# First-quarter queries ahead of a cross attention, the other quarters beside its first batches, and last-key values loaded in parts

## The diff under test

The loads are put in another order: the first quarter of x, the last context rows and the value weights come first, the last-key values are stored and only their first part (16 batches) is loaded early; the other three parts go behind the reloads for batches 4 to 7. The first quarter is normalised, turned and projected alone, with the keys and values of batches 0 and 1 around it; batch 0 is scored, and then the other quarters go through banks 4 and 5, with the exponentials of batch 0 between them. The first half of the angles is computed after that, and the second half, with its two sines, at the end of the cross attention. The addition of the output bias to x is moved from in front of GpSimd's first step to behind each of its first four steps. Left out of the diff below are the declarations of semaphores, the renumbering of the later norms, the other arguments cut to the own quarter in finish_norm, and five small angle operations on DVE that move together.

```diff
...
-        def finish_norm(v, n):
+        def finish_norm(v, n, first=0, last=T):
             done = [LN_STEPS * n]
+            own = slice(first, last)
...
-        def root(a, n):
+        def root(a, n, first=0, last=T):
             a.wait_ge(ln_step, LN_STEPS * n + 7)
-            a.activation(std[:, :], var[:, :], ACT.Sqrt).then_inc(std_ready, 1)
+            a.activation(std[:, first:last], var[:, first:last], ACT.Sqrt).then_inc(std_ready, 1)
...
         def _(sp):
-            sp.dma_start(small[:, 0, :], bc(raw_delta.unsqueeze(0), [128, 16])).then_inc(in_rot, 16)
-            for dst, src in ((cpos, cos_pos), (spos, sin_pos), (BM, own_sequence)):
-                sp.dma_start(dst[:, :], src).then_inc(in_rot, 16)
-            for n in range(4):
+            def load_x(n):
                 sp.dma_start(X[:, 4 * n:4 * n + 4, :], x[512 * n:512 * n + 512, :].rearrange("(t p) d -> p t d", p=128)).then_inc(in_x[n], 16)
-            sp.dma_start(I128[:, :], ident).then_inc(in_ident, 16)
-            sp.dma_start(CL[:, :], ctx_last).then_inc(in_last, 16)
-            for dst, src in ((WqS, wq), (WkS, wk), (WvS, wv), (WoS, wo), (HM, head_mask)):
-                sp.dma_start(dst[:, :], src).then_inc(in_wqk, 16)
-            sp.dma_start(boB[:, :], bc(bo.unsqueeze(0), [128, D])).then_inc(in_wqk, 16)
             def load_ctx(k, j):
                 if not isinstance(k, int) or k >= 4:
                     sp.wait_ge(v_proj, k - 3)
                 sp.dma_start(CR[:, j, :], ctxT[:, bass.ds(k * S, S)]).then_inc(in_ctx[j], 16)
-            for j in range(4):
+            load_x(0)
+            sp.dma_start(CL[:, :], ctx_last).then_inc(in_last, 16)
+            sp.dma_start(WvS[:, :], wv).then_inc(in_last, 16)
+            sp.dma_start(I128[:, :], ident).then_inc(in_ident, 16)
+            for dst, src in ((WqS, wq), (WkS, wk), (HM, head_mask)):
+                sp.dma_start(dst[:, :], src).then_inc(in_wqk, 16)
+            load_ctx(0, 0)
+            load_x(1)
+            load_ctx(1, 1)
+            sp.wait_ge(vl_copied, 1)
+            sp.dma_start(v_last, VL[:, :]).then_inc(vl_stored, 16)
+            load_x(2)
+            load_x(3)
+            sp.wait_ge(vl_stored, 16)
+            def load_last(n):
+                own = v_last[16 * n:16 * n + 16, :].unsqueeze(0)
+                sp.dma_start(VLB[:, 16 * n:16 * n + 16, :], bc(own, [128, 16, D])).then_inc(in_vl[n], 16)
+            load_last(0)
+            sp.dma_start(BM[:, :], own_sequence).then_inc(in_rot, 16)
+            for j in range(2, 4):
                 load_ctx(j, j)
+            sp.dma_start(small[:, 0, :], bc(raw_delta.unsqueeze(0), [128, 16])).then_inc(in_rot, 16)
+            for dst, src in ((cpos, cos_pos), (spos, sin_pos)):
+                sp.dma_start(dst[:, :], src).then_inc(in_rot, 16)
+            sp.dma_start(boB[:, :], bc(bo.unsqueeze(0), [128, D])).then_inc(in_wo, 16)
+            sp.dma_start(WoS[:, :], wo).then_inc(in_wo, 16)
             for dst, src in ((uqT[:, :, :], w_uqT), (ukT[:, :, :], w_ukT), (uvT[:, :, :], w_uvT), (woutS, w_out)):
                 sp.dma_start(dst, src).then_inc(in_attn, 16)
             sp.dma_start(WA[:, :, 1, :], w_qr).then_inc(wqr_in, 16)
             sp.dma_start(WQK[:, :, NH, :], w_kv.rearrange("p (c d) -> p c d", c=2)).then_inc(wqr_in, 16)
             sp.dma_start(WdqT[:, :], w_dqT).then_inc(wqr_in, 16)
-            sp.wait_ge(vl_copied, 1)
-            sp.dma_start(v_last, VL[:, :]).then_inc(vl_stored, 16)
-            sp.wait_ge(vl_stored, 16)
-            for n in range(4):
-                own = v_last[16 * n:16 * n + 16, :].unsqueeze(0)
-                sp.dma_start(VLB[:, 16 * n:16 * n + 16, :], bc(own, [128, 16, D])).then_inc(in_vl, 16)
             for j in range(4):
                 load_ctx(4 + j, j)
+            for n in range(1, 4):
+                load_last(n)
             sp.dma_start(GW[:, :], w_gate).then_inc(in_moe, 16)
             sp.dma_start(UW[:, :], w_up).then_inc(in_moe, 16)
             sp.dma_start(DW[:, :], w_down).then_inc(in_moe, 16)
...
-            g.wait_ge(in_wqk, 96)
+            g.wait_ge(in_wqk, 48)
+            g.wait_ge(q_scaled, 1)
+            for j in range(4):
+                mask_queries(j, j)
             g.wait_ge(in_rot, 64)
             for n in range(3):
                 g.tensor_tensor(CKB[:, n, :, 128:132], bc(BM[:, :].unsqueeze(1), [128, 2, 4]),
                                 bc(BM[:, :].unsqueeze(1), [128, 2, 4]), ALU.mult).then_inc(b["zeroed"], 1)
-            g.wait_ge(q_scaled, 1)
-            for j in range(4):
-                mask_queries(j, j)
-            g.wait_ge(ln_out, T)
-            for n in range(4):
+            def bias(n):
+                g.wait_ge(ln_out, 4 * n + 4)
                 s = slice(4 * n, 4 * n + 4)
                 g.tensor_tensor(X[:, s, :], X[:, s, :], bc(boB[:, :].unsqueeze(1), [128, 4, D]), ALU.add).then_inc(x_biased, 1)
-            g.wait_ge(q_scaled, 4)
-            g.wait_ge(in_vl, 64)
+            g.wait_ge(in_vl[0], 16)
+            g.wait_ge(in_wo, 32)
             for k in range(4):
                 step(k, k, 0)
+                bias(k)
+            g.wait_ge(q_scaled, 4)
+            for n in range(1, 4):
+                g.wait_ge(in_vl[n], 16)
             with g.Fori(1, T - 1) as i:
                 for j in range(4):
                     step(4 * i + j, j, i)
...
         def _(a):
-            a.wait_ge(in_rot, 64)
-            a.activation(small[:, 1, :], small[:, 0, :], ACT.Exp, scale=-1.0).then_inc(rot_act, 1)
-            a.wait_ge(rot_step, 5)
-            a.activation(small[:, 3, :], small[:, 2, :], ACT.Sin).then_inc(rot_act, 1)
-            a.activation(small[:, 5, :], small[:, 4, :], ACT.Sin).then_inc(rot_act, 1)
-            a.wait_ge(in_wqk, 96)
-            root(a, 0)
+            a.wait_ge(vl_proj, 1)
+            a.activation(VL[:, :], bank[6][0:B, 0:D], ACT.Copy).then_inc(vl_copied, 1)
+            root(a, 0, 0, 4)
             def normed_out(n):
                 a.wait_ge(ln_turned, n + 1)
-                a.activation(XLT[:, 512 * n:512 * n + 512], bank[n][:, :], ACT.Copy).then_inc(ln_copied, 1)
+                a.activation(XLT[:, 512 * n:512 * n + 512], bank[4][:, :], ACT.Copy).then_inc(ln_copied, 1)
             def scale_queries(n):
                 a.wait_ge(q_ready, n + 1)
-                a.activation(XL[:, 4 * n:4 * n + 4, :].rearrange("p t d -> p (t d)"), bank[n][:, :], ACT.Copy,
+                a.activation(XL[:, 4 * n:4 * n + 4, :].rearrange("p t d -> p (t d)"), bank[5][:, :], ACT.Copy,
                              scale=XD ** -0.5).then_inc(q_scaled, 1)
-            a.wait_ge(vl_proj, 1)
-            a.activation(VL[:, :], bank[6][0:B, 0:D], ACT.Copy).then_inc(vl_copied, 1)
-            normed_out(0)
-            for n in range(1, 4):
-                normed_out(n)
-                scale_queries(n - 1)
-            scale_queries(3)
...
+            normed_out(0)
+            scale_queries(0)
             for k in range(2):
                 k_copy(k, k)
                 v_copy(k, k)
+            root(a, 1, 4, T)
+            a.wait_ge(in_rot, 64)
+            a.activation(small[:, 1, :], small[:, 0, :], ACT.Exp, scale=-1.0).then_inc(rot_act, 1)
+            normed_out(1)
             exps(0, 0)
+            scale_queries(1)
+            for n in range(2, 4):
+                normed_out(n)
+                scale_queries(n)
             k_copy(2, 2)
             for k in range(4):
                 step(k, k)
...
+            a.wait_ge(rot_step, 5)
+            a.activation(small[:, 3, :], small[:, 2, :], ACT.Sin).then_inc(rot_act, 1)
+            a.activation(small[:, 5, :], small[:, 4, :], ACT.Sin).then_inc(rot_act, 1)
             a.wait_ge(absorbed, 3)
             a.activation(WQK[:, :, 0:NH, :].rearrange("p c h d -> p h c d"),
                          bank[0][:, :].rearrange("p (h c d) -> p h c d", h=NH, c=2), ACT.Copy).then_inc(absorbed_out, 1)
-            root(a, 1)
+            root(a, 2)
...
         def _(v):
-            v.wait_ge(in_rot, 64)
-            v.wait_ge(rot_act, 1)
-            sm = lambda n: small[:, n, :]
-            v.tensor_scalar(sm(1), sm(1), 1.0, None, ALU.add).then_inc(rot_step, 1)
...
-            for t in range(T):
-                if t % 4 == 0:
-                    v.wait_ge(in_x[t // 4], 16)
-                v.bn_stats(ST[:, t, :], X[:, t, :]).then_inc(x1_stats, 1)
+            def statistics(n):
+                v.wait_ge(in_x[n], 16)
+                for t in range(4 * n, 4 * n + 4):
+                    v.bn_stats(ST[:, t, :], X[:, t, :]).then_inc(x1_stats, 1)
+            def normalise_x(n):
+                for t in range(4 * n, 4 * n + 4):
+                    v.tensor_scalar(XL[:, t, :], X[:, t, :], mean[:, t:t + 1], rstd[:, t:t + 1], ALU.subtract, ALU.mult).then_inc(ln_out, 1)
+            statistics(0)
+            v.wait_ge(x1_stats, 4)
+            finish_norm(v, 0, 0, 4)
+            normalise_x(0)
```

(113 more changed lines are left out.)

## What the kernel has to compute

```python
# x: (64, 32, 128), ctx_1024: (64, 257, 128); 16 heads of 8
q = layernorm(x) @ Wq.T;  k = ctx @ Wk.T;  v = ctx @ Wv.T
attn = softmax(einsum('nqhd,nkhd->nhqk', q, k) / 8 ** 0.5)
x = x + einsum('nhqk,nkhd->nqhd', attn, v) @ Wo.T + bo
# the second layer's angles
theta = 1 / 10000 ** (2 * arange(16) / 32)
delta = -2 * pi * sigmoid(raw_delta)
angles = arange(32)[:, None] * theta + delta      # cos and sin of these rotate queries and keys
x = x + latent_attention(layernorm(x), angles)
x = x + top2_of_8_experts(layernorm(x))
```

## Baseline

| what | value |
|---|---|
| median of 3 runs | 564.31 us (563.33 to 565.19) |
| the profiled execution's own time | 566.38 us |
| span of that execution | 564.6 us |
| PE busy | 453.7 us (80% of the span) |
| DVE, ACT, POOL busy | 322.6, 318.2, 204.7 us |
| share of the chain that ended last | PE 71%, ACT 7%, DVE 5%, DMA 4%, issue 4% |
| loads of CR in that chain | 2% |

### One profiled run, no edit

One profiled execution on the slowest core, in us unless ns is written; L12 is line 12 of the kernel. 1 busy time (PEld: TensorE's weight loads), 2 busy tenths in 40 slices (PEclk: granted clock), 3 DMA queues, 4 the chain that ended last, 5 costly groups with the idle time before them and its releaser, 6 DMA issues.

```text
span 564.6 us, 14055 instructions
## 1 busy us (share of the span) xinstructions
PE 453.7 (80%) x4025; PEld 363.4 (64%) x4025; DVE 322.6 (57%) x902; ACT 318.2 (56%) x957; POOL 204.7 (36%) x422
## 2 busy tenths in 40 slices
PE   0998999999999999999558897673668776768680
PEld 0575777777777777777336786662657776758570
DVE  5365677777777777777334878556713332433333
ACT  3676688888888888888556776320023333334220
POOL 0443344444444444443100000000634565565540
PEclk9988899999999999999878999965559898998985
DMA  6856111111111111110000000020000111111107
GB/s 167 311 201 251 29 37 37 28 37 37 37 29 36 37 37 30 35 37 2 1 0 0 2 2 0 1 74 1 1 23 30 38 46 40 39 48 34 43 33 224
DMA packets 26751, 29.61 MB, mean 52 GB/s; under 512 B 4864, under 2 KB 24320, under 8 KB 25824
## 3 DMA queue, kind: packets, MB, share of 16 engines
q1 hardware_dynamic: 24224, 24.11, 13.6%
q0 software_dynamic: 2496, 5.12, 2.8%
HBM read 24.53 MB, written 4.69 MB: 52 GB/s over the span
## 4 chain that ended last, share of the span: by engine, by line
PE 71%; ACT 7%; DVE 5%; another core or an unknown queue 5%; DMA 4%; issue 4%; SPq 2%; POOL 1%; ACTq 0%; POOLq 0%; DVEq 0%
PE PS L1045 10%; PE PS L855 9%; PE PS L848 7%; PE PS L871 6%; PE PS L839 5%; PE PS L832 5%; PE PS L866 4%; PE PS L930 4%; PE PS L1053 3%; PE PS L1030 2%; PE PS L860 2%; DMA CR<-ctxT 2%; PE PS L960 2%; PE PS L1037 1%
## 5 line engine op out<-in xcount | busy, mean ns | idle before, releaser
L404 ACT ACTIVATE PR<-PS,nmax 128x257 f32<-128x257 f32 x256 | 118.0, 474 | 25.0 <-DVE nmax L581 25.0
L581 DVE TENSOR_REDUCE nmax<-PS 128x1 f32<-128x257 f32 x256 | 91.0, 418 | 63.5 <-PE PS L848 63.4
L855 PE MATMUL PS<-I,PR 128*128 128x128 f32 x512 | 67.6, 276 | 0.0
L296 POOL TENSOR_TENSOR O<-OM 128x64 f32<-128x64 f32 x64 | 20.4, 319 | 123.6 <-DVE OM L601 123.6
L1045 PE MATMUL PS<-XGT,GC 128*128 128x128 f32 x234 | 39.8, 313 | 27.9 <-ACT XGT L519 23.5
L855 PEld LDWEIGHTS PS<-I,PR 128*128 128x128 f32 x512 | 59.1, 143 | 0.3 <-issue 0.3
L361 POOL DMA_INDIRECT y_table<-YS,IDY x39 | 38.5, 988 | 46.0 <-DVE YS L773 40.8
L1045 PEld LDWEIGHTS PS<-XGT,GC 128*128 128x128 f32 x234 | 33.8, 217 | 32.4 <-ACT XGT L519 26.6
L404 ACT ACTIVATION_READ_ACCUMULATOR PR<-PS,nmax 128x1 f32 x256 | 51.9, 203 | 0.0
L768 DVE TENSOR_TENSOR H<-PS,SG 128x384 f32<-128x384 f32 x39 | 21.7, 557 | 50.6 <-ACT SG L524 22.6
L848 PE MATMUL PS<-KS,QM 32*128 32x257 f32 x512 | 46.8, 435 | 0.9 <-ACT PR L404 0.9
(11 more groups left out here) (186 smaller groups left out, 911.7 us busy)
## 6 DMA issues: line engine op xcount, KB each, us to landing
CR<-ctxT SPq DMA_DIRECT2D x64, 128.5 KB, 2.1
VLB<-v_last SPq DMA_DIRECT2D x4, 1024.0 KB, 7.7
Y<-y_table SPq DMA_DIRECT2D x8, 256.0 KB, 4.6
GW<-w_gate SPq DMA_DIRECT2D x1, 1536.0 KB, 6.7
UW<-w_up SPq DMA_DIRECT2D x1, 1536.0 KB, 11.1
DW<-w_down SPq DMA_DIRECT2D x1, 1536.0 KB, 12.6
X<-x SPq DMA_DIRECT2D x4, 256.0 KB, 3.6
x_table<-xe SPq DMA_DIRECT2D x4, 256.0 KB, 2.4
```

Source lines behind the costliest of these rows:

```text
L404: a.activation(PR[:, j % 2, gr, 0:S], src, ACT.Exp, bias=bias, accum_out=rsum[:, j % 2, gr:gr + 1]).then_inc(exped, 1)
L581: v.tensor_reduce(nmax[:, gr:gr + 1], bank[gr][:, 0:S], AX.X, ALU.max, negate=True).then_inc(max_ready, 1)
L855: ins = t.transpose(bank[4 + ch][:, 128 * gr:128 * gr + 128], PR[:, j % 2, gr, KC * ch:KC * ch + KC], I128[:, :])
```

## Timing with the edit

The kernel now needs 1.8% more time.

The change made the kernel slower. The median is 575.53 us over ten runs (571.99 to 580.57) against 565.59 us for the kernel before (ten runs, 561.42 to 568.64). The ratio is 1.0178 with a 95% interval of 1.0129 to 1.0227, which is 574.4 us on the scale of the 564.31 us of before. The forecast was 569.6 us with a range of 566.0 to 573.0: the direction holds, the size does not.

The account below looks back on a forecast made before the run. The prediction took the query projections before the first batches and the one transfer queue to set the time up to 52 us. Sum: 564.3 + 7.5 (late 3 MB) - 2.5 (front) + 0.3 (angles) = 569.6 us, range 566.0 to 573.0.

Parts of the forecast that it names:

- The term for the late 3 MB: In the transfer queue up to batch 8's load: everything waits for 3 MB more; 3.1 MB cost about 7.5 us.
- the front: Work up to the score of batch 1: estimated 2 to 3 us earlier, entered in the sum as -2.5 us.
- One half of the step: Between last scaled queries and batch 1's score, 5.3 us: keys, values and exponentials now run ahead; absorbed products stay.
- The other half: Batch 1's score still waits for all four quarters, now serial through one pair of banks with exponentials between; no separate size.
- The angles at the end: Angles computed at the end add some 0.3 us, most of them beside the last head sums.
- The prediction's strongest way to a faster kernel: Steps from batch 1 on keep all of roughly 12 us of earlier first score; near 560 us; chance of faster 0.10.

## Afterwards

### Why the prediction was wrong

**The main cause of the loss is the order of the transfers.** The change moves 3 MB of last-key values, which used to travel during the query chain, behind the context reloads for batches 4 to 7 and ahead of the expert tables. The keys of batch 8 are loaded behind all of it in the one queue. From the first transfer behind those reloads to the projection of batch 8's keys ("tail to keys"), the kernel before takes 16.74 us and the changed one 23.63 and 23.72 us in two traces: 6.9 to 7.0 us more, while TensorE waits 8.3 us instead of 2.1. Three runs show that this makes the loss:

- with these 3 MB, three parts of the table, put back ahead of the reloads the changed kernel took 561.54 us, 0.9978 of the kernel before (0.9937 to 1.0018), against 1.0178 (1.0129 to 1.0227) without that;
- with the three parts moved alone, in the kernel before, whose front stayed as it was, it took 570.88 us, a ratio of 1.0152 (1.0087 to 1.0217);
- with TensorE kept busy in the changed kernel's front, so that batch 1 was scored at 27.79 us, as before (27.64), the loss stayed at 2.2% (1.0216, 1.0172 to 1.026).

The first of these runs owes part of its gain to the clock: no fall followed its short wait, which gave back the 2.7 us by which its keys still landed late.

The Trainium skill, DMA: Bandwidth & Descriptors, section "Queues, rings and completion order", says that each DMA engine consumes the descriptors of a ring in order. The traces agree: tail to keys took 16.4 to 16.9 us in all four kernels without the three parts in between and 23.5 to 24.3 us in all four traces with them.

**The term for the late 3 MB was right.** The prediction put 7.5 us on it, from 3.1 MB at 404 to 437 GB/s; against the kernel before, tail to keys grew by 6.75 to 7.6 us in the four traces with the parts late.

**The step that failed is the front**, the work up to the score of batch 1. The prediction let batch 1 be scored 2 to 3 us earlier and subtracted 2.5 us. No trace with the new front shows it earlier: 28.32 and 32.06 us in two traces of the changed kernel, 27.64 before. The first score did move forward, from 23.76 to 13.84 us, but all 9.9 us are given back before the second. One half of the step held: from the last scaled query to the score of batch 1 it took 5.35 us before and takes 2.4 and 3.6 us now, so 1.7 to 3.0 us are saved there. The other half was named, a serial chain of the quarters through one pair of banks with exponentials in between, but got no price of its own: the last queries are scaled at 25.94 and 28.45 us instead of 22.29, 3.65 and 6.16 us later.

What makes the chain longer is seen in the rows. Before, four banks let the quarters overlap, and their scaled queries followed each other in 1.0 to 2.0 us. With one pair, each quarter waits for the one ahead: 2.4 us apart in the two kernels where TensorE's waits were filled with products that nothing reads and the clock stood at 1.00, and 3.5 to 3.6 us apart in the slower trace of the changed kernel, where the granted clock stood at 0.50, the level of 1.2 GHz, from 20 to 36 us and a quarter's projection took 2.07 us against 1.02. So the low clock explains the slower trace, but not the missing gain: with the clock held at 1.00 batch 1 still came at 27.79 and 28.36 us, against 28.32 us in the better trace of the changed kernel. One wait is also of the change's own making: ScalarE computes the angles' first exponential ahead of the second quarter's copy, not behind the query chain, and stands for its inputs for 2.1 and 2.6 us in the two traces. What that costs by itself is not shown: with the exponential moved back, the load of its table fell in front of batch 0's exponentials instead.

So the front is worth nothing in the better case, and had to stand in the sum as 0 to a loss, not as a gain. That also undid the range: with 0 for the front the same sum gives 572.1 us, near its upper end, and with the 0.8 and 5.0 us by which the late parts started behind the old time of the gate weights it gives 572.9 and 577.1 us, around the 574.4 measured.

**Through what the front acts.** It reaches batch 8's keys by the moment at which batch 3's values are projected, since the late parts and the tables are issued then. That moment follows the score of batch 1, which waits for all four quarters, and not the first score: the late parts started at 36.31 and 40.49 us, the gate weights before at 35.49.

**The angles at the end cost next to nothing.** The prediction put 0.3 us on them. From the last masking to the last residual, before takes 1.60 us (273.27 to 274.87) and the changed kernel 1.67 us (285.16 to 286.83).

**The prediction's strongest way to a faster kernel**, that the batches keep about 12 us of the earlier first score, is ruled out by the two scores: 9.9 us earlier at the first, 0.7 to 4.4 us later at the second.

**What is not settled:** in the second trace the attention ends 7.3 us later than before (284.38 against 277.05), while the measured ratio is worth 7.3 to 12.8 us, with 10.0 in the middle. With TensorE kept busy in the changed kernel's front the attention ends 6.9 us later and the ratio is worth 9.7 us or more. So some 2 to 3 us more seem to lie behind the attention, in work that the change does not touch. The traces put most of it into the expert products: from the first product with the gate weights to the first load of the results they take 131.8 us before, 132.6 to 134.1 us in the three traces with the new front and the parts late, 126.9 to 128.1 us in the three with the new front and the parts early, and 129.8 us with the parts late behind the old front. The granted clock over that stretch varies from 0.87 to 0.94, but the longer stretches are not always those with the lower clock, and no run here shows what sets them.

### What to carry to other kernels

In a queue that is served in order, moving a load "out of the way" charges it to the first load behind it that somebody waits for: list what is issued between the last issue held back by an event and that landing, in bytes, and look for the stretch where the queue falls empty. An early first result is no gain while the second still needs all of the old work; follow the saved time to the event that gates the end. Give a serial chain between two engines a price of its own, per pass and with its hops, and again at the clock that its waits may leave; here a pass took 2.4 us at the higher clock and 3.5 to 3.6 us at the lower one, where overlapped passes had taken 1.0 to 2.0 us.

### What the hardware showed that was not expected

A short wait can be followed by a loss larger than itself. In the kernel before, a wait of 2.1 us for batch 8's keys is followed by 8 us at a granted clock of 0.55 to 0.60, and the next keys come 6.4 us after. With waits of 1.2 to 1.65 us, in three kernels with the new front and the three parts early, the clock stayed at 1.00, and the next keys came after 3.75 us in each. In the four traces with the three parts late a wait of 8.3 to 9.0 us is followed by the next keys after 6.2 to 6.8 us. So the price of the low clock behind the wait is 2.4 to 3.0 us there, about the same as the 2.65 us behind the short one. No run changed the length of the wait alone, so at what length the clock falls is not shown.

The same front runs differently from execution to execution: two traces of the changed kernel score batch 1 at 28.32 and 32.06 us, with the clock at 1.00 from 24 to 28 us in one and at 0.50 from 20 to 36 us in the other. The Trainium skill, TensorE: Matmul & The Clock Gate, section "Part 1: The HAM clock gate", calls the throttled state the default that activity releases, and the moment of the change run-variable. The traces agree: products that nothing reads, put into the waits, held the clock at 1.00 from 16 to 28 us in both kernels that had them. They brought no time that can be measured: with the three parts early, 1.0017 (0.9977 to 1.0057) with these products and 0.9978 (0.9937 to 1.0018) without.
